# Re-sequencing the four engine order strings of an eight-core two-layer transformer kernel

### What is the reference?

```python
x = x + linear_attention(layernorm(x))   # 8 heads of 32: relu(q), relu(k), vk = v_pad @ k.T,
                                         # out = (vk @ q)[:-1] / (vk @ q)[-1], then @ w_proj.T + b_proj
x = x + moe(layernorm(x))                # top_expert = argmax(x @ Wg.T)
                                         # expert 0: gelu(x @ W0a.T + b0a) @ W0b.T + b0b
                                         # expert 1: relu(x @ W1a.T + b1a) @ W1b.T + b1b
                                         # out = out0 * mask0 + out1 * (1 - mask0)
x = x + attention(layernorm(x))          # 16 heads; q @ k is (128 x 128): softmax over features,
                                         # y = softmax(q @ k / sqrt(128)) @ v, then @ Wo + bo
x = x + ffn(layernorm(x))                # w1, w2 ternary: gelu(x @ w1q.T + b1) @ w2q.T + b2
```

### Which lines change?

The four strings change from the second half of the first attention on. No stage is added or dropped, none changes engine, and no instruction, buffer or wait condition is edited.

```diff
 PE_ORDER = """
-heat.0 wc.wk heat.4 T.0.0 T.0.1 wc.wq K.0 T.0.2 T.0.3 K.1 q.0 ks.0 K.2 q.1 K.3 X.0 X.1 ks.1 ks.2 ks.3 X.2 X.3 q.2 OT.0
-vk q.3 M OT.1 pr.0 OT.2 pr.1 OT.3 pr.2 pr.3 T.1.0 T.1.1 H.0.0.0 H.0.1.0 H.0.0.1 H.0.1.1 H.0.2 H.0.3 H.1.0 Y.0.0 H.1.1
-H.1.2 H.1.3 T.1.2 T.1.3 Y.0.1 H.2.0 H.2.1 H.2.2 Y.1.0 ws fs H.2.3 H.3.0 Y.1.1 Y.2.0 H.3.1 H.3.2 H.3.3 vt.0 vt.1 Y.2.1
-Y.3.0 Y.3.1 G.0 G.1 RW.0 G.2 G.3 RW.1 kb.0 kb.1 kb.2 s.0 s.1 RW.2 t.0 RW.3 t.1 U.0 U.1 o.0 o.1 heat.1 heat.5 T.3.0
-T.3.1 heat.2 h3.0 h3.1 h3.2 h3.3 y3.0 y3.1 y3.2 y3.3
+heat.0 wc.wk heat.4 T.0.0 T.0.1 wc.wq K.0 T.0.2 T.0.3 K.1 q.0 ks.0 K.2 q.1 K.3 X.0 X.1 ks.1 ks.2 ks.3 X.2 X.3 q.2 vk
+q.3 OT.0 M OT.1 pr.0 OT.2 pr.1 OT.3 pr.2 T.1.0 pr.3 T.1.1 H.0.0.0 H.0.1.0 H.0.0.1 H.0.1.1 H.0.2 H.0.3 H.1.0 H.1.1
+T.1.2 H.1.2 H.1.3 T.1.3 Y.0.0 Y.0.1 H.2.0 H.2.1 Y.1.0 ws H.2.2 H.2.3 fs vt.0 H.3.0 Y.1.1 H.3.1 H.3.2 H.3.3 Y.2.0
+Y.2.1 Y.3.0 Y.3.1 G.0 vt.1 G.1 RW.0 G.2 G.3 RW.1 kb.0 kb.1 kb.2 s.0 s.1 RW.2 t.0 RW.3 t.1 U.0 U.1 o.0 o.1 heat.5
+heat.1 T.3.0 T.3.1 heat.2 h3.0 h3.1 h3.2 h3.3 y3.0 y3.1 y3.2 y3.3
 """
 ACT_ORDER = """
-W.wk T.0.0 T.0.1 W.wq K.0 T.0.2 T.0.3 W.w0a q.0 K.1 R.0.0 R.0.1 q.1 K.2 K.3 R.0.2 R.0.3 pre.gelu.0 W.w0b W.w1a W.w1b
-xk q.2 OT.0 q.3 M fa.0 OT.1 OT.2 fa.1 fa.2 OT.3 N.1.0 N.1.1 T.1.0 T.1.1 H.0.0 H.0.1 H.0.2 H.0.3 H.1.0 fa.3 W.wo3 N.1.2
-N.1.3 T.1.2 T.1.3 H.1.1 H.1.2 H.1.3 W.wo0 W.k H.2.0 H.2.1 H.2.2 H.2.3 H.3.0 W.wo1 H.3.1 ws N.2.1 H.3.2 H.3.3 R.2.0
-pre.exp.1 R.2.1 vt.0 N.2.2 vt.1 R.2.2 W.wo2 N.2.3 R.2.3 evG sx s.0 s.1 pre.gelu.2 t.0 evR t.1 U.0 U.1 T.3.0 T.3.1 h3.0
-h3.1 h3.2 h3.3
+W.wk T.0.0 T.0.1 W.wq K.0 T.0.2 T.0.3 W.w0a q.0 K.1 R.0.0 R.0.1 q.1 K.2 K.3 R.0.2 R.0.3 pre.gelu.0 W.w0b xk q.2 W.w1a
+q.3 OT.0 M OT.1 fa.0 fa.1 OT.2 W.w1b N.1.0 OT.3 T.1.0 N.1.1 T.1.1 fa.2 H.0.0 H.0.1 H.0.2 N.1.2 H.0.3 N.1.3 T.1.2
+H.1.0 fa.3 H.1.1 W.wo2 T.1.3 H.1.2 H.1.3 H.2.0 W.wo1 H.2.1 W.wo3 W.k ws H.2.2 H.2.3 H.3.0 H.3.1 W.wo0 H.3.2 vt.0
+H.3.3 R.2.0 N.2.1 R.2.1 pre.exp.1 N.2.2 vt.1 R.2.2 N.2.3 R.2.3 evG sx s.0 s.1 pre.gelu.2 t.0 t.1 evR U.0 U.1 T.3.0
+T.3.1 h3.0 h3.1 h3.2 h3.3
 """
 DVE_ORDER = """
 ...
-lD.1 nd.0 lN.0 xk nd.1 vk lD.2 nd.2 M lD.3 nd.3 pr.0 S.1.0 pr.1 S.1.1 pr.2 pr.3 T.1.0 T.1.1 S.1.2 S.1.3 lW.w0b.0
-lW.w1a.1 lH.0.0 lH.0.1 lH.0.2 lH.0.3 mk.0 mb.0 mk.1 Y.0.0 mb.1 T.1.2 T.1.3 lH.1.0 lH.1.1 lH.1.2 lH.1.3 lH.2.0 lH.2.1
-Y.0.1 Y.1.0 mk.2 mb.2 S.2.0 fs lH.2.2 N.2.0 lH.2.3 Y.1.1 ft.0 S.2.1 mk.3 lH.3.0 Y.2.0 lH.3.1 lW.wo3 lH.3.2 lH.3.3 mb.3
-Y.2.1 Y.3.0 S.2.2 ft.1 Y.3.1 S.2.3 lR.2.2 lR.2.3 ft.2 evG ft.3 lsx kb.0 kb.1 kb.2 s.0 s.1 p.0 pb.0 p.1 ft.4 ft.5 evR
-pb.1 wb.0 wb.1 ft.6 o.0 S.3.0 o.1 S.3.1 N.3.0 N.3.1 T.3.0 T.3.1 ft.7 h3.0 h3.1 lg.0 lg.1 h3.2 h3.3 lg.2 lg.3 y3.3
+lD.1 nd.0 lN.0 xk nd.1 lD.2 vk nd.2 M lD.3 nd.3 pr.0 S.1.0 pr.1 S.1.1 pr.2 T.1.0 S.1.2 pr.3 T.1.1 lW.w0b.0 lH.0.0
+lH.0.1 lW.w1a.1 S.1.3 lH.0.2 mk.0 lH.0.3 mk.1 mb.0 mb.1 Y.0.0 T.1.2 lH.1.0 lH.1.1 T.1.3 lH.1.2 Y.0.1 lH.1.3 lH.2.0
+lH.2.1 Y.1.0 S.2.0 lW.wo3 mk.2 lH.2.2 N.2.0 Y.1.1 lH.2.3 mb.2 fs mk.3 lH.3.0 lH.3.1 S.2.1 mb.3 lH.3.2 Y.2.0 lH.3.3
+Y.2.1 Y.3.0 S.2.2 Y.3.1 S.2.3 lR.2.2 ft.0 lR.2.3 ft.1 ft.2 ft.3 evG lsx kb.0 kb.1 kb.2 s.0 s.1 p.0 ft.4 p.1 pb.0 wb.0
+evR ft.5 ft.6 pb.1 wb.1 o.0 S.3.0 o.1 S.3.1 N.3.0 N.3.1 T.3.0 T.3.1 ft.7 h3.0 h3.1 lg.0 lg.1 h3.2 lg.2 h3.3 lg.3 y3.3
 """
 POOL_ORDER = """
-S.0.0 S.0.1 B.0.1 S.0.2 lR.0.1 S.0.3 lW.w0a.1 lR.0.2 lR.0.3 B.0.2 bdiff B.0.0 B.0.3 lN.1 lN.2 lN.3 lW.w1b.0 S.1.0
-S.1.1 lW.w0a.0 lW.w1b.1 lW.w0b.1 lW.w1a.0 S.1.2 S.1.3 B.1.0 B.1.1 B.1.3 B.1.2 wf S.2.0 S.2.1 lW.wo0 lW.k.1 lR.2.1
-lW.k.0 lR.2.0 S.2.2 B.2.0 S.2.3 lW.wo1 lW.wo2 S.3.0 S.3.1 B.3.0
+S.0.0 S.0.1 B.0.1 S.0.2 lR.0.1 S.0.3 lW.w0a.1 lR.0.2 lR.0.3 B.0.3 lN.1 B.0.2 lN.2 B.0.0 lW.w0a.0 lN.3 S.1.0 S.1.1
+lW.w1a.0 B.1.1 lW.w1b.1 lW.w0b.1 B.1.0 S.1.2 bdiff S.1.3 lW.w1b.0 wf B.1.2 S.2.0 lW.k.0 B.1.3 B.2.0 S.2.1 lW.wo2
+lR.2.1 lR.2.0 lW.wo0 S.2.2 lW.wo1 S.2.3 lW.k.1 S.3.0 S.3.1 B.3.0
 """
```

### What did one profiled run look like?

One profiled execution on the slowest core, in us unless ns is written; L12 is line 12 of the kernel. 1 busy time (PEld: TensorE's weight loads), 2 busy tenths in 40 slices (PEclk: granted clock), 3 DMA queues, 4 the chain that ended last, 5 costly groups with the idle time before them and its releaser, 6 DMA issues.

```text
span 134.9 us, 2471 instructions; the slowest of 8 cores (133.7 to 134.9 us)
## 1 busy us (share of the span) xinstructions
PE 129.5 (96%) x835; PEld 116.6 (86%) x835; DVE 99.0 (73%) x246; ACT 77.4 (57%) x147; POOL 65.3 (48%) x74
## 2 busy tenths in 40 slices
PE   6989999999999999999999999999999999998991
PEld 4769999998887989898979989999898888986990
DVE  2039999799875979655399998668398689986672
ACT  0075999985696499579913649905811047502720
POOL 4001278898679991399902079198980000015000
PEclk9999999999999999999999999999999999999999
DMA  4999999920003979600000000000000000000002
GB/s 121 240 300 260 291 348 265 325 92 5 0 2 78 287 278 291 239 1 0 0 5 0 2 0 0 5 0 0 0 0 0 5 0 0 0 0 5 5 0 78
DMA packets 3037, 11.91 MB, mean 88 GB/s; under 512 B 336, under 2 KB 848, under 8 KB 2384
## 3 DMA queue, kind: packets, MB, share of 16 engines
q1 hardware_dynamic: 3024, 11.74, 28.8%
HBM read 11.48 MB, written 0.26 MB: 87 GB/s over the span
## 4 chain that ended last, share of the span: by engine, by line
PE 79%; DVE 8%; DMA 6%; issue 2%; POOL 1%; ACT 1%; DVEq 0%; SPq 0%; ACTq 0%; POOLq 0%
PE ps L923 63%; PE ps L914 10%; DMA x<-in_x 6%; PE ps L959 3%; DVE den L747 1%; PE ps L1004 1%; DVE den L750 1%; DVE qk L407 1%; POOL rstd L492 1%; PE ps L938 1%; DVE stats L691 1%; DVE Q L416 1%; PE ps L1181 1%; PE ps L1100 1%; DVE rden L751 1%
## 5 line engine op out<-in xcount | busy, mean ns | idle before, releaser
L492 POOL TENSOR_TENSOR rstd<-mv,mhalf 128x2 f32<-128x2 f32 (+1 forms) x14 | 10.0, 713 | 43.5 <-DVE mv L697 43.5
L594 ACT ACTIVATE hh<-ps,cols 128x512 fp32r<-128x512 f32 x16 | 11.3, 707 | 10.1 <-PE ps L923 10.1
L518 POOL TENSOR_TENSOR x<-x,rowc 128x512 f32<-128x512 f32 x10 | 12.9, 1300 | 7.4 <-ACT xn L382 4.8
L691 DVE BATCH_NORM_STATS2 stats<-x 128x6 f32<-128x256 f32 x26 | 9.8, 416 | 7.1 <-DMA x<-in_x 6.8
L359 DVE TENSOR_TENSOR hl<-ps,hh 128x512 fp32r<-128x512 f32 x16 | 10.9, 688 | 5.3 <-ACT ps L595 5.0
L382 ACT ACTIVATE xn<-x,shift,rstd 128x256 f32<-128x256 f32 x14 | 7.6, 594 | 5.8 <-POOL shift L500 5.8
L595 ACT ACTIVATE ps<-ps,cols 128x512 f32<-128x512 f32 x16 | 10.9, 681 | 0.0
L554 ACT ACTIVATE xTh<-ps 128x512 fp32r<-128x512 f32 (+1 forms) x10 | 5.2, 558 | 8.4 <-PE ps L959 8.4
L938 PE MATMUL ps<-ones 128*128 128x512 f32 x25 | 8.5, 484 | 1.3 <-DVE ones L669 1.3
L706 DVE TENSOR_TENSOR xTl<-ps,xTh 128x512 fp32r<-128x512 f32 (+1 forms) x10 | 6.2, 632 | 3.6 <-ACT xTh L554 3.6
L793 DVE SCALAR_TENSOR_TENSOR x<-ps,mask,x 128x256 f32<-128x256 f32 x16 | 7.0, 477 | 2.5 <-PE ps L923 2.4
(11 more groups left out here) (210 smaller groups left out, 416.9 us busy)
## 6 DMA issues: line engine op xcount, KB each, us to landing
wo_raw<-in_wo SPq DMA_DIRECT2D x1, 2048.0 KB, 10.0
x<-in_x SPq DMA_DIRECT2D x1, 1024.0 KB, 7.5
rowc<-in_rows SPq DMA_DIRECT2D x1, 1024.0 KB, 15.3
f1raw<-in_f SPq DMA_DIRECT2D x1, 1024.0 KB, 18.5
f2raw<-in_f SPq DMA_DIRECT2D x1, 1024.0 KB, 20.2
w0a_raw<-in_w0a SPq DMA_DIRECT2D x1, 512.0 KB, 9.0
w0b_raw<-in_w0b SPq DMA_DIRECT2D x1, 512.0 KB, 10.9
w1a_raw<-in_w1a SPq DMA_DIRECT2D x1, 512.0 KB, 12.6
```

The costliest lines, as they stand in the source:

```text
L492: nc.gpsimd.tensor_tensor(rstd[:, n % 4, 0:w], mv[:, n % 4, 0:w, 1], mhalf[:, 0:w], ALU.pow).then_inc(rstd_ready, 1)
L518: nc.gpsimd.tensor_tensor(xs, xs, bias.to_broadcast([P, 2, C]), ALU.add).then_inc(biased, 1)
L594: nc.scalar.activation(hh[e][:, f, :], bank, func, bias=bias)
L691: last = nc.vector.bn_stats(stats[:, n % 8, i, 0:6], x[:, t, :])
```

### How long did it take before?

| | before |
|---|---|
| time, median of 3 (lowest to highest) | 136.95 us (136.82 to 137.04) |
| span of the profiled execution, slowest core (all cores) | 134.9 us (133.7 to 134.9) |
| PE busy | 129.5 us (96%) |
| DVE busy | 99.0 us (73%) |
| ACT busy | 77.4 us (57%) |
| POOL busy | 65.3 us (48%) |
| granted clock, both dies | 1.000 |
| PE's share of the chain that ended last | 79% |

### What happened to the run time?

The kernel needs nearly the same time, 0.46% more.

The changed kernel took 137.7 us (median of 6 runs, 137.34 to 137.82) against 137.0 us for the kernel before in the same session (136.82 to 137.18): a ratio of 1.0046, interval 1.0033 to 1.0059. The granted clock is 1.000 on both dies, as before.

What follows compares the result with a forecast made beforehand. The prediction took TensorE as the bound, busy 129.5 us of 134.9. Its sum, plus 0.2 minus 0.15 us, was no change that counts: 137.0 us, range 136.3 to 137.8.

Steps and rivals of the forecast that it cites:

- The gap ahead of q.3: First attention: q.3 shares a bank with q.2, and vk alone doesn't cover its evacuation; about 0.3 us of waiting.
- M's evacuation: First attention, ScalarE: OT.0's evacuation stands ahead of M's, so pr.0 begins near 34.2 and not 33.77; plus 0.4 us.
- The way from pr.0 to the mixture: From pr.0 to the mixture's first block: that block starts at about 43.5, formerly as if at 43.3; plus 0.2 us.
- the same delay: The later start of pr.0, plus 0.4 us, said to reach T.1.1 through the norm's chain.
- the hidden transpose: End of first attention: T.1.0, its evacuation hidden behind pr.3; 136.4 us if the early gap stays closed.
- T.1.0 ahead of pr.3: End of first attention: T.1.0's evacuation hides behind pr.3, where about 0.8 us was waiting before.
- thin margins: In the mixture, every low part was expected ready before its matmul, by 0.1 to 1 us.
- crumbs: Short TensorE waits in the mixture, of which 0.1 to 0.2 us would be regained; minus 0.15 us in the sum.
- The named way to a slower kernel: In the mixture, w1a's low half behind lH.0.1 or T.1.3's behind Y.0.0 breaks a margin: 0.5 us of waits, 137.5 us.
- a broken margin: A low part in the mixture coming late for its matmul, with 0.5 us of new waits: 137.5 us.

### Why the time was in the range and the sum was still wrong

The main cause of the 0.6 us is one move, OT.0 (the transpose of the first attention's first output pair) from ahead of vk to behind q.3. With it alone put back, the changed kernel took 136.78 us, 1.0006 [0.9990, 1.0022] of the kernel before, where the changed kernel stands at 1.0046. It costs twice: about 0.3 us directly (pr.0, the first projection, starts at 24.91 and not 24.62 us from the first transpose), and about 0.35 us by making one small VectorE operation (the addition of a constant to the divisors of pair 3) meet a GpSimd operation (15.46 us from pr.0 to H.1.0 and not 15.10). Against it stands a gain of 0.10 us that the rest of the new order has. The second part needs the changed GpSimd list as well: with OT.0 moved in the kernel before, everything comes 0.28 us later and no more. Times here are starts on TensorE, means of eight cores, unless a core is named; H.1.0 is the first block of the mixture that uses w1a. The prediction had 137.0 us and no change as the likeliest, range 136.3 to 137.8; measured were 137.7 against 137.0.

- **The gap ahead of q.3.** The prediction said that vk alone doesn't cover ScalarE's evacuation of the shared bank, that M's evacuation falls behind, and that the projection pr.0 starts 0.4 us later. The gap is right: pr.0 starts 0.31 us later from the first transpose, and 0.28 us later when only OT.0 was moved in the kernel before, which then took 1.0021 [1.0009, 1.0034] of its time. M's evacuation did not fall behind: from M to pr.0 it takes 1.55 us before and 1.54 after. That part of the 0.4 us wasn't there.
- **The way from pr.0 to the mixture: the step that failed.** The prediction said that "the same delay reaches T.1.1 through the norm's chain" and put the net loss at the mixture at 0.2 us, that is, that the hidden transpose would earn back 0.2 of the 0.4. Measured at H.1.0 it is 0.57: instead of earning, this stretch lost 0.26 us. The chain was passed on from before with its old durations, but the order of GpSimd had changed as well: its low part of w0a now ran from 35.15 to 36.43 us, and VectorE's operation on 16 numbers, issued at 35.42, took 1.04 us and not 0.17. The residual addition of pair 0 came 0.89 us later, 0.44 of it by this hold, and TensorE waited 0.79 us ahead of T.1.0 (core 0). With the GpSimd stage moved between the two norms' stages, the operation took 0.17 us, the wait 0.42 us, and the stretch from pr.0 to H.1.0 15.15 us instead of 15.46.
- **T.1.0 ahead of pr.3.** The prediction said that the evacuation hides behind pr.3. It does, and with the chain on time the new order has the shorter stretch from pr.0 to H.1.0, by 0.10 us (15.10 with OT.0 put back, 15.20 before). With the chain late the same order costs: 15.46 us, and 15.29 with T.1.0 back behind pr.3. So the late norm costs 0.36 us with its transpose moved up, and 0.09 without.
- **The mixture and the second attention.** The prediction said that the low parts come in time by thin margins, with 0.15 us of crumbs regained. Regained was nothing on balance: H.1.0 to the end takes 83.00 us, where before had 82.98, and 83.00 or 83.01 in four rearrangements of the changed kernel. The named way to a slower kernel, w1a's low half behind lH.0.1, is at most 0.1 us here: in H.1.0 the matmuls on that half last 0.56 us for 0.47. On core 0 the half was done 0.08 us ahead of them (49.99 and 50.07 us), so what the 0.09 us wait for isn't shown. With the attention of before in front of the new rest that half did come late, and the matmuls on it started 0.22 us later.

The terms were 0.4 - 0.2 - 0.15, near enough nothing; the measured ones, counted from the first transpose, are 0.31 + 0.26 + 0.02 = 0.59 us, in line with 0.46% of 137 us, which is 0.63. The range held the time because it left room for a broken margin, though the one that broke was not the one named: that the time lies in it is luck as far as the mechanism goes.

The Trainium skill, "SBUF — State Buffer", section "Who interferes with whom", states a mechanism: VectorE's `tensor_scalar` can run in a mode that uses a port pair shared with GpSimd, and whoever issues first gets that pair for the whole instruction while the other is fully blocked. No row here shows the ports; with the blocking the trace agrees: the operation ended at 36.46 us, 0.03 after GpSimd's at 36.43. Read against the new GpSimd list, that section would have pointed to the stretch that the prediction missed.

### What carries over to other kernels?

When stages of several engines are reordered at once, don't carry the durations of the old trace over to the new order unread: here a short VectorE operation cost 0.17 us or the rest of what GpSimd was doing, and a shift of 0.3 us decided which. Look for the head of the critical chain (here the residual addition) and ask what GpSimd is doing when the small operations ahead of it are issued. And a stage moved up to fill the pipe gains only as long as its input is early: here it gained 0.10 us with the input on time, and made the same late input cost 0.36 us and not 0.09.

### What did the runs show of the hardware?

- The same 128x16 operation (L750) took 0.17 us with GpSimd idle and up to 1.11 us beside a GpSimd `tensor_tensor`. Wherever it was longer than 0.2 us, in all eight kernels on all eight cores, it ended 0.02 to 0.05 us behind the end of the GpSimd instruction in whose span it began (examples: 36.46 and 36.43, 33.13 and 33.10, 35.81 and 35.79).
- Issued 0.03 us ahead of a GpSimd instruction of 1.28 us it took 0.17 us (34.85 and 34.88; 0.02 to 0.10 us ahead on the eight cores of that kernel). So the cost is what is left of GpSimd's instruction, or nothing.
- A full-size VectorE operation with both inputs in SBUF was held as well: 1.44 us for lN.0 from 27.86, with GpSimd busy till 28.76, where it took 0.69 us with GpSimd idle. The reductions (L747) beside the same GpSimd instructions kept their 0.67 to 0.69 us.
